# Causal attention with query and key chunks turned by transposing DMAs, and maximum units on two PSUM banks

## What was changed

Query and key chunks are turned by `dma_start_transpose` on SyncE's queue, one DMA of 128 x 1024 bf16 for the key and one for the query of each chunk, from the packed rows straight into the operands; TensorE's transposes and ScalarE's copies of them are gone. The operands are laid out by token tile first. The turns of the group after next are issued at steps 28, 32, 36 and 39 of a stage, as its predecessor in the same buffers is used up. The maximum units alternate between `sq0` and `sq1`; `misc` is left to the turns of the maxima and of the outputs.

```diff
-TURN_AT = {0: (1, "K"), 1: (1, "Q"), 6: (2, "K"), 7: (2, "Q"), 17: (3, "K"), 18: (3, "Q")}
-TURN_NEXT_AT = {32: (0, "K"), 33: (0, "Q")}
+TURN_AT = {28: 0, 32: 1, 36: 2, 39: 3}
...
-TURN_STEPS = {*TURN_AT, *TURN_NEXT_AT, *MAX_AT, *OUT_AT, MAX_LAST_AT, OUT_LAST_AT}
-SPARE = 2
-UNIT_BANK, UNIT_BEFORE = [], []
-_last = {0: -2, 1: -1, SPARE: None}
-for _s in range(NSTEP):
-    for _h in range(HG):
-        _clear = (_s not in TURN_STEPS or _h <= 1) and (_s - 1 not in TURN_STEPS or _h >= 4)
-        _b = min((b for b in _last if _clear or b != SPARE), key=lambda b: -HG * NSTEP if _last[b] is None else _last[b])
-        UNIT_BANK.append(_b)
-        UNIT_BEFORE.append(_last[_b])
-        _last[_b] = HG * _s + _h
...
+UNIT_BANK = [u % 2 for u in range(HG * NSTEP)]
+UNIT_BEFORE = [u - 2 for u in range(HG * NSTEP)]
...
+        def turn(sp, g, par, c):
+            for dst, src in ((kT, ktok), (qT, qtok)):
+                sp.dma_start_transpose(dst[par][:, 4 * c:4 * c + 4, :, :].rearrange("p t a k -> p (t a) k"),
+                                       src[:, 4 * c:4 * c + 4, :, :].rearrange("p t h r -> p (t h r)"))\
+                  .then_inc(turned[c], 16)
...
+            if ga is None and lo == 0:
+                need(sp, st_done, 2 * NSTEP * gb)
+                sp.wait_ge(pads_set, 1)
+                sp.wait_ge(qk_packed, gb + 1)
+                for c in range(NCH):
+                    turn(sp, gb, pb, c)
...
+                if gt is not None and s in TURN_AT:
+                    if s == min(TURN_AT):
+                        sp.wait_ge(qk_packed, gt + 1)
+                    if ga is not None:
+                        sp.wait_ge(st_done, 2 * NSTEP * ga + 2 * (CHUNK_START[3] + 4 * TURN_AT[s] + 4))
+                    turn(sp, gt, gt % 2 if ga is None else par, TURN_AT[s])
...
         def pool_qk(pool, steps, g, slot_):
-            need(pool, turned, 8 * g)
+            for c in range(NCH):
+                need(pool, turned[c], 32 * g)
...
-            def turn(g, c, kind):
-                n = 8 * g + 2 * c + (kind == "Q")
-                take_misc(pe, (turn_read, n + 1))
-                need(pe, qk_packed, g + 1)
-                view = misc[:, :].bitcast(BF16).rearrange("p (a t) -> p a t", a=2)
-                src = ktok if kind == "K" else qtok
-                for a_ in range(2):
-                    for t in range(4):
-                        m = pe.transpose(view[:, a_, tok(t)],
-                                         src[:, 4 * c + t, 2 * a_:2 * a_ + 2, :].rearrange("p h r -> p (h r)"),
-                                         identb)
-                m.then_inc(turned, 1)
...
                 if s in CHUNK_START and h == 0:
-                    pe.wait_ge(turn_read, 8 * g + 2 * c + 2)
+                    pe.wait_ge(turned[c], 32 * (g + 1))
...
-                if UNIT_BANK[u] == SPARE:
-                    take_misc(pe, (max_done, HG * NSTEP * g + (u + 1)))
-                else:
-                    need(pe, max_done, HG * NSTEP * g + (UNIT_BEFORE[u] + 1))
-                o = sq_ring[UNIT_BANK[u]]
+                need(pe, max_done, HG * NSTEP * g + (UNIT_BEFORE[u] + 1))
+                o = sq[UNIT_BANK[u]]
...
-            def read_turn(g, gpar, c, kind):
-                n = 8 * g + 2 * c + (kind == "Q")
-                act.wait_ge(turned, n + 1)
-                view = misc[:, :].bitcast(BF16).rearrange("p (a t) -> p a t", a=2)
-                to = kT if kind == "K" else qT
-                act.activation(to[gpar][:, :, 512 * c:512 * c + 512], view, ACT.Copy).then_inc(turn_read, 1)
```

More of the change, by code:

```diff
@@ L62 @@
 OUT_AT = {CHUNK_END[c] + 2: c for c in range(NCH - 1)}
-TURN_STEPS = {*TURN_AT, *TURN_NEXT_AT, *MAX_AT, *OUT_AT, MAX_LAST_AT, OUT_LAST_AT}
-SPARE = 2
-UNIT_BANK, UNIT_BEFORE = [], []
-_last = {0: -2, 1: -1, SPARE: None}
-for _s in range(NSTEP):
-    for _h in range(HG):
-        _clear = (_s not in TURN_STEPS or _h <= 1) and (_s - 1 not in TURN_STEPS or _h >= 4)
-        _b = min((b for b in _last if _clear or b != SPARE), key=lambda b: -HG * NSTEP if _last[b] is None else _last[b])
-        UNIT_BANK.append(_b)
-        UNIT_BEFORE.append(_last[_b])
-        _last[_b] = HG * _s + _h
-for _b in range(2):
-    UNIT_BEFORE[UNIT_BANK.index(_b)] = _last[_b] - HG * NSTEP
-LAST_SPARE = _last[SPARE]
+UNIT_BANK = [u % 2 for u in range(HG * NSTEP)]
+UNIT_BEFORE = [u - 2 for u in range(HG * NSTEP)]
 WINDOWS = {(1, "gather"): (0, 8), (2, "scatter"): (8, 16), (2, "gather"): (16, 24),
@@ L199, in q_operand @@
         def q_operand():
-            return part(T).bitcast(BF16).rearrange("p (a t) -> p a t", a=2)
+            return part(T).bitcast(BF16).rearrange("p (t a k) -> p t a k", a=2, k=P)
         qT, kT = [q_operand()], [q_operand()]
@@ L224, in build @@
         masked = [consts[:, 128 + 256 * i:384 + 256 * i].bitcast(BF16) for i in range(2)]
-        masked.append(sb("masked", [P, 512], BF16)[:, :])
         mpart = sb("mpart", [P, 2, 4, HG, NCH])
@@ L257, in build @@
         misc = ps("misc", [P, 512])
-        sq_ring = sq + [misc]
         banks = [st[0][:, 0, :], st[0][:, 1, :], st[1][:, 0, :], st[1][:, 1, :]]
@@ L298, in build @@
         qk_packed, v_packed = sem("qk_packed"), sem("v_packed")
-        turned, turn_read = sem("turned"), sem("turn_read")
+        turned = [sem(f"turned{c}") for c in range(NCH)]
         m_loaded = [sem(f"m_loaded{c}") for c in range(NCH)]
@@ L364, in sp_attention @@
             pb = None if gb is None else nxt(ga, par, gb)
-            for s in range(*(part_ or (0, NSTEP))):
+            lo, hi = part_ or (0, NSTEP)
+            if ga is None and lo == 0:
[4 more added lines that the diff above has]
+                    turn(sp, gb, pb, c)
+            if part_ == (NSTEP, NSTEP):
+                sp.wait_ge(down_done, NS * LAYERS)
+                sp.wait_ge(qk_packed, gt + 1)
+                for c in range(NCH):
+                    turn(sp, gt, 1 - pb, c)
+            for s in range(lo, hi):
                 if gb is not None and s in MAX_AT:
@@ L390, in max_to @@
                 row = 64 * (h % 2) + MROW
-                sp.dma_start(qT[par][row:row + 2, h // 2, 512 * c:512 * c + 512],
-                             mT[c % 2][2 * h:2 * h + 2, :]).then_inc(m_loaded[c], 16)
+                sp.dma_start(qT[par][row:row + 2, 4 * c:4 * c + 4, h // 2, :],
+                             mT[c % 2][2 * h:2 * h + 2, :].rearrange("e (t k) -> e t k", k=P))\
+                  .then_inc(m_loaded[c], 16)
         QUAD = 4
@@ L440, in _ @@
                 fill(sp_attention, sp, l, "gather")
+            sp_attention(sp, None, None, 0, 1, 0, -GL, (NSTEP, NSTEP))
             bodies(sp, sp_attention, *L0)
@@ L443, in _ @@
             bodies(sp, sp_attention, *L1, peel=PEEL1)
-            sp.wait_ge(turned, 8 * 3 * GL)
+            for c in range(NCH):
+                sp.wait_ge(turned[c], 32 * 3 * GL)
             sp.dma_start(moe_w, a["moe_w"]).then_inc(moe_in, 16)
@@ L620, in scores_t @@
                 for b in range(2):
-                    m = pe.matmul(st[a_][:, b, off:512], kT[gpar][rows[b], a_, tok(j)],
-                                  qT[gpar][rows[b], a_, 512 * c + off:512 * c + 512], start=True, stop=j < 4 * c)
+                    m = pe.matmul(st[a_][:, b, off:512], kT[gpar][rows[b], j, a_, :],
+                                  qT[gpar][rows[b], 4 * c + off // P:4 * c + 4, a_, :], start=True, stop=j < 4 * c)
                 if j >= 4 * c:
@@ L635, in scores @@
                 if s in CHUNK_START and h == 0:
-                    pe.wait_ge(turn_read, 8 * g + 2 * c + 2)
+                    pe.wait_ge(turned[c], 32 * (g + 1))
                 n = min(512, (t + 1) * P - 512 * kc)
                 u = HG * s + h
-                if UNIT_BANK[u] == SPARE:
-                    take_misc(pe, (max_done, HG * NSTEP * g + (u + 1)))
-                else:
-                    need(pe, max_done, HG * NSTEP * g + (UNIT_BEFORE[u] + 1))
-                o = sq_ring[UNIT_BANK[u]]
+                need(pe, max_done, HG * NSTEP * g + (UNIT_BEFORE[u] + 1))
+                o = sq[UNIT_BANK[u]]
                 rows = slice(64 * (h % 2), 64 * (h % 2) + 64)
-                pe.matmul(o[:, 0:n], qT[gpar][rows, h // 2, tok(t)], kT[gpar][rows, h // 2, 512 * kc:512 * kc + n],
+                pe.matmul(o[:, 0:n], qT[gpar][rows, t, h // 2, :], kT[gpar][rows, 4 * kc:4 * kc + n // P, h // 2, :],
                           start=True, stop=True).then_inc(sq_done, 1)
@@ L669, in attn_pe @@
                 return
[L670 to L673, removed]
+            if ga is not None:
+                prev[:] = [(mT_read, 4 * ga + (NCH - 1)) if gp is None else (y_done, 4 * gp + (NCH - 1))]
             lo, hi = part_ or (0, NSTEP)
-            if ga is None and lo == 0:
-                turn(gb, 0, "K")
-                turn(gb, 0, "Q")
             for s in range(lo, hi):
@@ L693, in attn_pe @@
                     scores(gb, pb, s, next(units))
```

(21 more changed lines are left out.)

## What the kernel has to compute

```python
x  = L0_attn_x                                   # (1, 2048, 128) float32
xn = layernorm(x)
x  = x + L0_attn(xn) + L0_ffn(xn)                # 16 heads of width 8, rotary, q/k norm; 4 layers of top-1 of 16 experts
xn = layernorm(x)
x  = x + L1_attn(xn) + L1_ffn(xn)                # multi-query attention; a block with attention and 4 weighted experts

# each of the three attentions, over 2048 tokens and 16 heads:
scores = einsum("bhtd,bhsd->bhts", q, k) / sqrt(8)
att    = softmax(where(causal, -inf, scores), axis=-1)
y      = einsum("bhts,bhsd->bhtd", att, v)
```

## The kernel as it stood

| | |
|---|---|
| median of 3 runs | 2064.86 us (2064.35 to 2065.09) |
| the profiled execution, its own time | 2068.54 us |
| its span in the trace | 2065.9 us |
| granted TensorE clock, mean | 0.89 |
| busy: TensorE / VectorE / ScalarE / GpSimd | 1745.8 / 1394.3 / 1169.3 / 292.3 us |
| chain that ended last | TensorE 64%, VectorE 20%, issue 5%, ScalarE 4%, GpSimd 4%, DMA 2% |
| reductions of whole units (L1169), bank `sq` | 972 times 684 ns |
| the same, bank `misc` | 180 times 683 ns |
| reductions on the diagonal (L1165), bank `sq` | 576 times 488 ns |
| copies of turned chunks (L969) | 96 times 1024 ns, 98.3 us |

### Its profile

The page is one execution under the profiler, slowest core; times in us unless marked ns, Lnnn a source line. Parts: engine busy times, 40 slices in busy tenths (PEclk is TensorE's granted clock), DMA queues, the critical chain, the costliest instruction groups (busy, mean ns, idle before and its releaser), DMA issues.

```text
span 2065.9 us, 36437 instructions
## 1 busy us (share of the span) xinstructions
PE 1745.8 (85%) x13524; PEld 815.7 (39%) x13524; DVE 1394.3 (67%) x3656; ACT 1169.3 (57%) x1589; POOL 292.3 (14%) x330
## 2 busy tenths in 40 slices
PE   4853968769799999985689898999999999999798
PEld 3853936639333323223222233333333332323355
DVE  4534364473688888803768898888898989891322
ACT  2321413314377777795213777777777777778643
POOL 3033031240320100000040313010101101000000
PEclk8875957859799999998556999999999999999899
DMA  7211202102100000000000000000000000000000
GB/s 269 61 44 42 61 26 61 55 31 61 30 2 2 2 1 2 2 1 1 1 1 1 2 1 2 2 2 2 2 1 2 1 2 2 2 1 36 1 1 21
DMA packets 42060, 43.21 MB, mean 21 GB/s; under 512 B 4656, under 2 KB 37808, under 8 KB 40480
## 3 DMA queue, kind: packets, MB, share of 16 engines
q1 hardware_dynamic: 37280, 30.47, 4.6%
q0 software_dynamic: 4608, 10.43, 1.6%
HBM read 25.09 MB, written 15.40 MB: 20 GB/s over the span
## 4 chain that ended last, share of the span: by engine, by line
PE 64%; DVE 20%; issue 5%; ACT 4%; POOL 4%; DMA 2%; DVEq 0%; ACTq 0%; POOLq 0%
PE oacc L660 18%; PE sq L646 15%; DVE mpart L1169 9%; PE st L897 6%; PE sq L907 5%; DVE consts L1165 4%; PE st L621 3%; PE st L803 3%; POOL xs_dram L507 3%; PE misc L591 3%; ACT xT L989 2%; PE misc L646 2%; DVE masked L1165 2%; PE sq L813 1%; PE st L751 1%
## 5 line engine op out<-in xcount | busy, mean ns | idle before, releaser
L1169 DVE TENSOR_REDUCE mpart<-sq 128x1 f32<-128x512 f32 x972 | 629.2, 684 | 121.8 <-PE sq L646 95.3
L646 PE MATMUL sq<-big 64*128 64x512 bf16 (+3 forms) x1548 | 545.5, 385 | 106.9 <-DVE mpart L1169 63.1
L989 ACT ACTIVATE big<-st 128x1024 f32<-128x1024 f32 x480 | 429.8, 895 | 215.8 <-PE st L621 122.7
L660 PE MATMUL oacc<-big 128*32 128x512 f32 (+3 forms) x1920 | 446.1, 543 | 1.4 <-ACT big L980 1.4
L660 PE MATMUL oacc<-xT,big 128*32 128x512 f32 (+3 forms) x1920 | 446.1, 543 | 0.0
L989 ACT ACTIVATE xT<-st 128x1024 f32<-128x1024 f32 x480 | 429.3, 894 | 0.4
L621 PE MATMUL st<-big 64*128 64x512 bf16 (+3 forms) x1920 | 384.2, 350 | 28.1 <-ACT xT L989 18.6
L646 PEld LDWEIGHTS sq<-big 64*128 64x128 bf16 x1548 | 135.8, 94 | 601.9 <-DVE mpart L1169 426.7
L1165 DVE CUSTOM_DVE_ANT_0 consts<-sq,mask_row 128x384 bf16<-128x384 f32 (+3 forms) x576 | 265.6, 488 | 47.1 <-PE sq L646 36.3
L969 ACT ACTIVATE big<-misc 128x1024 bf16<-128x1024 bf16 x96 | 98.3, 1024 | 159.0 <-PE misc L591 159.0
L1068 ACT ACTIVATE y<-st 128x512 f32<-128x512 f32 x124 | 74.1, 597 | 169.1 <-PE st L897 169.1
(11 more groups left out here) (203 smaller groups left out, 1845.6 us busy)
## 6 DMA issues: line engine op xcount, KB each, us to landing
big<-in_w SPq DMA_DIRECT2D x8, 1024.0 KB, 13.6
y<-xs_dram SPq DMA_DIRECT2D x28, 256.0 KB, 3.0
ys_dram<-big SPq DMA_DIRECT2D x28, 256.0 KB, 2.4
big<-big SPq DMA_DIRECT2D x192, 2.0 KB
xs_dram<-big POOLq DMA_DIRECT2D x1, 1984.0 KB, 13.4
big<-in_moe_w SPq DMA_DIRECT2D x1, 1728.0 KB, 6.9
x<-in_x SPq DMA_DIRECT2D x1, 1024.0 KB, 5.5
xs_dram<-xn,slot POOLq DMA_INDIRECT x64, 2.2
```

Source lines behind the costliest of these rows:

```text
L646: pe.matmul(o[:, 0:n], qT[gpar][rows, h // 2, tok(t)], kT[gpar][rows, h // 2, 512 * kc:512 * kc + n], start=True, stop=True).then_inc(sq_d ...
L660: m = pe.matmul(oacc[32 * h:32 * h + 32, off:512], vpad[gpar][:, j, h, :], probs[s % 2][h // 2][:, h % 2, off:512], start=(j == 0), stop=( ...
L989: act.activation(probs[s % 2][a_][:, :, off:512], st[a_][:, :, off:512], ACT.Exp)\
L1169: dve.tensor_reduce(m, unit[:, 0:n], AX.X, ALU.max).then_inc(max_done, 1)
```

## A guess before measuring

The TensorE-VectorE loop, with VectorE nearly full, was taken as the bound. Ten weighing stages at about +8 us each give +80 us, two others gain about 2 us each: 2141 us predicted, range 2115 to 2165.

## Timing with the edit

Slower: a run takes 5.4% more time than it did.

| | before | after |
|---|---|---|
| median | 2064.98 us (2064.35 to 2069.64) | 2178.67 us (2175.23 to 2178.95) |
| the profiled execution, its span | 2065.9 us | 2173.4 us |
| ratio after / before | | 1.0542 (1.0523 to 1.056) |

The change makes the kernel 5.4% slower, by 113.7 us. The forecast was 2141 us, 76 us slower, with a range up to 2165: the direction came true, the size did not.

What follows compares the result with a forecast made beforehand.

Steps and rivals of the forecast that it cites:

- the direction: Whole kernel: predicted slower, chance 0.92, against 0.03 for the same time and 0.05 for faster.
- The loop of a plain step: TensorE-VectorE loop in weighing stages: two banks make a matmul wait one reduction more, 2.49 + 0.61 = 3.10 us.
- the full-width steps: Twelve three-bank steps per weighing stage with full 512-column units: each loses 0.61 us, 7.3 us together.
- What eight turns give back with two banks: Eight turns per weighing stage: each saves 3.36 - 3.10 = 0.26 us, slightly more in short steps, 2.5 us together.
- The DMAs are hidden: Transposing DMAs: some ten steps pass before their data is used, so their time was put at nothing.
- steps with diagonal units: Twelve three-bank steps per weighing stage touching the diagonal: each loses an estimated 0.3 us, 3.5 us together.
- the stages without weighing: The two attention stages without weighing: predicted to gain about 2 us each.
- The way to the other side: Rival in weighing stages: two banks keep up, steps take 2.49 us, 70 us saved, about 1995 us; faster had chance 0.05.
- ten stages with weighing: The ten attention stages that weigh one head group while taking the next's maxima: about +8 us each, +80 us together.

## Looking back

### Why the direction was right and the size too small

A stage has 40 steps. In each, TensorE makes four maximum units, one per head, which VectorE reduces, and between the third and the fourth it multiplies another group of heads with its values (the weighing). The main cause, by runs: the maximum units lost their third bank. With the bank taken away alone, and TensorE's transposes kept, the kernel took 2194.2 us, 1.0587 times the kernel before; with the transposing DMAs kept and the bank put back it took 1992.11 us, 0.962 times the kernel before. The change as made lies between, at 1.0542 (2178.67 us). The loss is the bank's: on two banks as on three, an undisturbed stage is shorter with the DMAs (114.6 us against 116.1, 98.0 against 105.2).

- **The loop of a plain step was sized right.** The prediction said that with two banks the third unit's matmul waits for the first unit's reduction instead of the fourth's before it, one reduction later, so 2.49 + 0.61 = 3.10 us. Measured: 2.49 before, and 3.08 to 3.09 in the full-width steps that no turn touches, with the bank alone taken away too. The weighing stands behind the third unit in TensorE's program and starts after it, so it is late too, and so is the next fourth unit.
- **What eight turns give back with two banks was sized a little too high.** The forecast was 0.26 us each and more in short steps, 2.5 us per stage. In the six full-width steps 3.36 became 3.08 to 3.09; the two short ones gained 0.21 and 0.29; the eight together gained 2.1 us.
- **The DMAs are hidden, as forecast**: 3.2 us to landing, issued some ten steps ahead. TensorE's one wait for them, 5.5 us, came ahead of its first unit, which started at 256.88 us against 256.99 before.
- **The term that was mis-sized: steps with diagonal units**, in which a unit has fewer columns. The prediction put the loss of twelve such steps at 0.3 us each. Steps with 384, 256 and 128 columns went from 2.23, 1.78 and 1.32 to 2.71, 2.12 and 1.62 us, and those with 512 from 2.49 to 3.09: 5.1 us per stage, 0.42 each, not 3.5. Against that the full-width steps lost 6.0 us, not 7.3. The prediction counted twelve of them on three banks, but the schedule closes the spare bank in the step after a turn as well: ten lost 0.60 us, and two, each behind a turn of the outputs, stayed at 3.39. In five of the ten stages one more step, the fifth, became 0.6 to 1.2 us longer (last section). Net 9.4 to 9.5 us in an undisturbed stage instead of 8, some 14 us over ten stages.
- **The step that was wrong in sign: the stages without weighing.** The prediction let them gain 2 us each and read no row of such a stage. Counted up to their last fourth unit, they lost 4.8 and 6.0 us. It is the bank that turns the sign: with the DMAs kept and the bank put back these two stages were 2.2 and 7.8 us shorter than before, with the bank alone taken away 2.5 and 10.7 us longer. Of the 4.8 us, 3.4 came in a single step, where VectorE worked beside GpSimd (last section). In the second stage, TensorE is at 1.2 GHz in both kernels (granted clock 0.53 before, 0.50 after). There two banks can't feed VectorE, as the next two sets of rows show, TensorE's unit matmuls of the kernel after:

```profile
1121.31 1.20 PE L644 MATMUL sq<-big 64*128 64x512 bf16 x2 [0.19 <-DVE mpart L1136]
1122.70 1.20 PE L644 MATMUL sq<-big 64*128 64x512 bf16 x2 [0.18 <-DVE mpart L1136]
```

  and of the kernel before, in the same stage:

```profile
1092.33 0.61 PE L646 MATMUL misc<-big 64*128 64x512 bf16 x1
...
1092.93 1.20 PE L646 MATMUL sq<-big 64*128 64x512 bf16 x2
...
1094.13 0.60 PE L646 MATMUL misc<-big 64*128 64x512 bf16 x1
```

  After, two units take 1.39 us, 0.70 each; before, three units take 1.80 us from one `misc` to the next, 0.60 each, which is VectorE's own pace. A matmul of 0.60 us, at half the clock, no longer hides behind one reduction.
- **Not foreseen:** three stages with short falls of TensorE's clock lost 12.7, 11.8 and 10.6 us, and VectorE was slower beside GpSimd in steps where it had not been before. Both are shown in the last section.
- **The way to the other side, two banks that keep up and about 1995 us, did not occur.** A gain of that size is real, but it needs the third bank: the DMAs with that bank reached 1992.11 us, 80.9 us below the kernel before as measured with them (2073.02 us). On three banks a turn cost 0.87 us, since it also closed the spare bank for that step and the next; on two banks it cost 0.28.

The sum, by the two traces, each stage counted up to its last fourth unit: ten stages with weighing 100.9 us (forecast 80), two without 10.8 (forecast -4), all the rest -4.2, together 107.5 us, the difference of the spans. So the stages without weighing are 14.8 us of the miss, those with weighing 20.9. The medians differ by 113.7. The other 6.2 us are no part of the traces: the execution of the kernel before that was profiled, at 2068.54 us, was above its median, that of the kernel after, at 2175.23, the fastest of four.

### What to carry to other kernels

Before a change trades a buffer for something else, write the loop through the engines as a sum: here matmul to reduction, reductions until the bank is free, then the work that stands behind in the engine's program. Here one bank fewer cost one reduction more in that loop, 0.60 us, although the matmul of 0.39 us is shorter than the reduction. And work that leaves an engine pays by what it unblocks: the same transposes, moved to DMAs, were worth 3.8% of the time while the bank they freed was given to the loop, and no more than about 0.4%, at the edge of what the runs resolve, when it was not.

### What the runs showed of the hardware

TensorE's clock fell in the middle of dense attention. Windows of the kernel after (busy us with counts of PE, PEld, DVE, ACT, POOL, then the granted clock), a stretch of 3.4 us and the one after it:

```profile
1187.50:1190.90 3.40, 3.40 (x17) 0.86 (x19) 1.42 (x3) 1.38 (x3) 0.00 (x0) 0.51 0.00 0
1191.00:1207.00 16.00, 11.95 (x77) 2.76 (x77) 13.53 (x22) 12.70 (x14) 1.05 (x1) 1.00 0.01 1
```

The kernel before, and the DMAs with three banks, over the attention that follows the stretch at half clock:

```profile
1118.50:1944.00 825.50, 760.26 (x6720) 262.12 (x6718) 670.10 (x1731) 621.11 (x762) 98.89 (x114) 1.00 0.01 4
```

```profile
1088.00:1865.00 777.00, 720.69 (x6273) 232.88 (x6265) 664.13 (x1728) 571.03 (x707) 98.58 (x114) 1.00 0.11 20
```

With three banks the granted clock stays at 1.00 (2.4 GHz) there. With two it fell to 1.2 GHz for 3.4 us six times in the kernel after, from 1187.5 to 1638.0, and the weighing's matmuls took 1.07 us instead of 0.62. With two banks alone it fell in this part too (0.51 from 1215.8 to 1219.2), and not once with three. In the 8 us ahead of the first of the six, TensorE had waited for reductions in short diagonal steps, for 0.60, 0.52, 0.29 and 0.55 us. That this waiting brings the falls is read from the four kernels side by side; no run tested it by itself.

VectorE was held up beside GpSimd at the end of the first stage without weighing. The timeline of VectorE after:

```profile
545.00 4.24 DVE L1352 TENSOR_SCALAR xn<-xn,wtop 128x128 f32<-128x128 f32 x4
```

that of GpSimd:

```profile
545.04 1.17 POOL L499 COPY big<-big 128x512 f32<-128x512 f32 x2
546.15 1.72 POOL L477 CAST big<-big 128x512 bf16<-128x512 f32 x3
```

and VectorE before, with GpSimd still issuing DMAs:

```profile
544.37 0.86 DVE L1385 TENSOR_SCALAR xn<-xn,wtop 128x128 f32<-128x128 f32 x4
```

Four scalings that took 0.86 us took 4.24 beside GpSimd's packing, and the step that they stand in became 3.4 us longer. The casts of the packing start at 546.15 here; in the kernel before they started at 607.93, after a wait of 59.78 us for a turn by TensorE, which the DMAs took away. That the overlap makes the scalings longer was not tried alone. The Trainium skill, SBUF — State Buffer, section Who interferes with whom, has `tensor_scalar` among the operations that can take the port pair which VectorE shares with GpSimd, with the later one blocked in full; the 4.24 us agree with it.

The same shows in the fifth step of five later stages, where VectorE casts the maxima, or subtracts the cast, while GpSimd packs (here with an operation from 1404.73 to 1405.89). The cast in the kernel after:

```profile
1405.01 0.92 DVE L1089 CAST mtok<-negm 128x16 bf16<-128x16 f32 x1
```

and in the same step of the kernel before:

```profile
1342.38 0.18 DVE L1122 CAST mtok<-negm 128x16 bf16<-128x16 f32 x1
```

In the kernel before, the packing ran later and met the cast of the 25th step instead (0.67 us at 1395.6), and that step is 0.5 us shorter in the kernel after, so most of this cost was moved and not added. With two banks and TensorE's turns the fifth step stayed at 3.31 us in all these stages.
